# The down product as one plain fp32 matmul instead of three fp32r ones

**Trace summary.** The page is one execution under the profiler, slowest core; times in us unless marked ns, Lnnn a source line. Parts: engine busy times, 40 slices in busy tenths (PEclk is TensorE's granted clock), DMA queues, the critical chain, the costliest instruction groups (busy, mean ns, idle before and its releaser), DMA issues.

```text
span 554.1 us, 8248 instructions
## 1 busy us (share of the span) xinstructions
PE 495.1 (89%) x2680; PEld 249.5 (45%) x2680; DVE 414.5 (75%) x1283; ACT 305.2 (55%) x641; POOL 181.5 (33%) x182
## 2 busy tenths in 40 slices
PE   1699999889787808999999999999998999999996
PEld 0466556546443202333333333333343666666663
DVE  4959697947748806999999999999855678685752
ACT  3344446435334505777777777777767544444442
POOL 6465345413425200212121212121321335354443
PEclk9999999979988767999999999999999999999998
DMA  8840000300313140010101010000000000000000
GB/s 237 176 95 0 1 2 0 90 11 1 96 78 77 78 124 19 2 69 23 68 21 69 22 64 25 3 1 3 1 2 1 1 1 1 0 21 20 1 20 19
DMA packets 17647, 21.38 MB, mean 39 GB/s; under 512 B 2308, under 2 KB 15044, under 8 KB 17604
## 3 DMA queue, kind: packets, MB, share of 16 engines
q1 hardware_dynamic: 17604, 20.86, 13.2%
HBM read 12.79 MB, written 4.19 MB: 31 GB/s over the span
## 4 chain that ended last, share of the span: by engine, by line
PE 66%; DMA 7%; DVE 6%; SPq 5%; ACT 2%; POOL 2%; issue 1%; POOLq 0%; ACTq 0%; DVEq 0%
PE ps L893 11%; PE ps L880 11%; PE ps L861 10%; PE ps L698 6%; PE ps L700 5%; PE ps L699 5%; PE ps L755 4%; PE ps L742 3%; SPq L344 3%; DMA Qs<-parts 3%; DMA Qs<-srow 3%; PE ps L758 2%; PE ps L756 2%; DVE m L1191 2%; ACT pr L677 1%
## 5 line engine op out<-in xcount | busy, mean ns | idle before, releaser
L677 ACT ACTIVATE pr<-ps 128x512 f32<-128x512 f32 (+3 forms) x384 | 159.9, 496 | 73.2 <-PE ps L880 72.6
L436 POOL TENSOR_TENSOR hl<-pr,hh 128x512 fp32r<-128x512 f32 x80 | 103.2, 1290 | 131.0 <-ACT hh L525 130.9
L880 PE MATMUL ps<-Qs,Ks 128*128 128x512 bf16 (+3 forms) x384 | 116.2, 336 | 16.4 <-DMA Qs<-srow 15.6
L1195 DVE CUSTOM_DVE_ANT_0 ps<-ps,mask 128x128 f32<-128x128 f32 (+3 forms) x256 | 121.7, 501 | 10.2 <-PE ps L861 9.0
L861 PE MATMUL ps<-Ks,Qs 128*128 128x512 bf16 (+3 forms) x384 | 118.3, 337 | 12.0 <-DMA Qs<-parts 8.1
L1191 DVE TENSOR_REDUCE m<-ps 128x1 f32<-128x512 f32 x128 | 87.7, 685 | 35.7 <-PE ps L861 35.7
L476 POOL TENSOR_SCALAR_AFFINE_SELECT pr<-pr 128x512 f32<-128x512 f32 x64 | 42.2, 659 | 198.7 <-ACT pr L677 198.7
L500 ACT ACTIVATE pr<-ps 128x512 f32<-128x512 f32 x80 | 47.8, 598 | 100.0 <-PE ps L700 99.1
L1098 DVE TENSOR_TENSOR pr<-ps,pr 128x512 f32<-128x512 f32 x80 | 55.2, 689 | 59.5 <-ACT pr L500 48.8
L893 PE MATMUL ps<-pr,Vs 128*9 128x512 f32 (+3 forms) x768 | 80.8, 493 | 2.4 <-ACT pr L677 1.8
L880 PEld LDWEIGHTS ps<-Qs,Ks 128*128 128x128 bf16 x384 | 36.0, 98 | 100.3 <-ACT pr L677 67.7
(11 more groups left out here) (124 smaller groups left out, 589.3 us busy)
## 6 DMA issues: line engine op xcount, KB each, us to landing
Ks<-parts SPq DMA_DIRECT2D x16, 288.0 KB
Qs<-parts SPq DMA_DIRECT2D x48, 96.0 KB
parts<-oT SPq DMA_DIRECT2D x16, 192.0 KB, 3.3
Qs<-pads SPq DMA_DIRECT2D x1, 1792.0 KB
Ks<-pads SPq DMA_DIRECT2D x1, 1792.0 KB
out_dram<-x SPq DMA_DIRECT2D x4, 256.0 KB, 2.3
x<-in_x SPq DMA_DIRECT2D x1, 768.0 KB, 10.5
oT<-in_w_gate SPq DMA_DIRECT2D x1, 640.0 KB, 5.2
```

The lines of the kernel that those rows point to most:

```text
L436: pool.tensor_tensor(hl[:, g % 2, :], hid_h[:, g % 2, :], hh[:, g % 2, :].bitcast(F32), ALU.subtract)\
L677: act.activation(pr[:, U % NPB, h, 0:w], ps[:, st_bank(i), 0:w], ACT.Exp).then_inc(exp_done, 1)
L880: pe.matmul(ps[:, st_bank(i), 0:w], Ks[:, n, j // TC, h, (j % TC) * P:(j % TC + 1) * P], Qs[:, n, cc, h, CH - w:CH], start=True, stop=True ...
L1195: dve.tensor_tensor_reduce(out=ps[:, bank, 0:w], in0=ps[:, bank, 0:w], in1=mask[:, CH - w:CH], scale=1.0, scalar=-3e38, op0=ALU.add, op1=A ...
```

**Starting point.**

| what | before |
|---|---|
| span of the profiled execution | 554.1 us |
| busy: PE, DVE, ACT, POOL | 495.1, 414.5, 305.2, 181.5 us |
| PE busy from 430 to 500 us (second feed-forward pass) | 70.0 of 70 us |
| PE busy from 20 to 110 us (first pass) | 85.7 of 90 us |
| L755, L756, L758, the down product on PE | 80 each, mean 498, 399, 400 ns |
| L525, rounding of h on ACT | 80, mean 622 ns, 49.8 us |
| L436, rest of h on GpSimd | 80, mean 1290 ns, 103.2 us |
| PE idle before L796 for normalised tokens (DVE L1035) | 4.2 us |
| L1090, a DVE cast, at 22.14 us and at 79.17 us | 0.20 and 1.24 us |
| L436 on GpSimd at 79.07 us | 1.28 us |

**Reference program.**

```python
def _L0_ffn_ref(x, Wg, We_gate, We_up, We_down, Ws_gate, Ws_up, Ws_down, Wsg):
    ...
    gates = jax.nn.softmax(xt @ Wg.T, axis=-1)
    scores, inds = jax.lax.top_k(gates, TOP_K)
    ...
    h = jax.nn.silu(g) * u
    y_all = jnp.einsum('teh,edh->ted', h, We_down)
    ...
    shared = jax.nn.silu(xt @ Ws_gate.T) * (xt @ Ws_up.T) @ Ws_down.T
    y = y + jax.nn.sigmoid(xt @ Wsg.T) * shared
```

**Modification.** The down weights are loaded straight into the tile that the matmul reads; they and h are no longer split. One fp32 matmul per block reads h itself, DVE waits for that matmul before it writes the same buffer of h again, and the down product runs two blocks behind instead of three. At the end of the first pass the woven attention steps are moved by one place.

```diff
-        wdh = sb("wdh", [P, NF, D], F32R)
-        wdl = sb("wdl", [P, NF, D], F32R)
+        wd = sb("wd", [P, NF, D])
...
-            sp.dma_start(wd_in, w_down.rearrange("(f p) d -> p f d", p=P)).then_inc(wd_loaded, 16)
+            sp.dma_start(wd[:], w_down.rearrange("(f p) d -> p f d", p=P)).then_inc(wd_loaded, 16)
...
-            pool.wait_ge(high_parts, 4)
-            pool.tensor_tensor(wdl[:], wd_in, wdh[:].bitcast(F32), ALU.subtract).then_inc(wdl_ready, 1)
-
-            def low_h(s, g):
...
-                pool.wait_ge(s["hh_ready"], g + 1)
-                pool.tensor_tensor(hl[:, g % 2, :], hid_h[:, g % 2, :], hh[:, g % 2, :].bitcast(F32), ALU.subtract)\
-                    .then_inc(s["hl_ready"], 1)
...
-                def high_h(self, g):
...
-                    act.activation(hh[:, g % 2, :], hid_h[:, g % 2, :], ACT.Copy).then_inc(self.s["hh_ready"], 1)
...
-            high(wdh[:], wd_in, wd_loaded)
...
-                        pe.wait_ge(wdl_ready, 1)
-                    pe.wait_ge(self.s["hh_ready"], g + 1)
+                        pe.wait_ge(wd_loaded, 16)
+                    pe.wait_ge(self.s["h_ready"], g + 1)
                     if f == 0:
                         ge(pe, self.s["yT_ready"], c)
-                    y, high = ps[:, Y_BANK, :], hh[:, f % 2, :]
-                    pe.matmul(y, wdh[:, f, :], high, start=f == 0, stop=False)
-                    pe.matmul(y, wdl[:, f, :], high, start=False, stop=False)
-                    pe.wait_ge(self.s["hl_ready"], g + 1)
-                    pe.matmul(y, wdh[:, f, :], hl[:, f % 2, :], start=False, stop=f == NF - 1).then_inc(self.s["h_used"], 1)
+                    pe.matmul(ps[:, Y_BANK, :], wd[:, f, :], hid_h[:, f % 2, :], start=f == 0, stop=f == NF - 1)\
+                        .then_inc(self.s["h_used"], 1)
...
-                            self.down(c * NF + f - 3)
+                            self.down(c * NF + f - 2)
...
-                    if f == -3:
+                    if f == -2:
                         pe.wait_ge(first.s["h_ready"], NCH * NF)
                         a_turn(0, EARLY)
                         a_turn(0, EARLY + 1)
+                        a_turn(0, EARLY + 2)
...
-                    ge(dve, s["hl_ready"], g - 1)
+                    ge(dve, s["h_used"], g - 1)
                     dve.tensor_tensor(hid_h[:, f % 2, :], ps[:, c_bank(self.use, g), :], su[:, g % 3, :], ALU.mult).then_inc(s["h_ready"], 1)
```

More of the change, by code:

```diff
@@ L225, in macaron @@
         pr = sb("pr", [P, NPB, HQ, CH])
-        hh = sb("hh", [P, 2, CH], F32R)
-        hl = sb("hl", [P, 2, CH], F32R)
         hid = pr[:].rearrange("p b h t -> p (b h) t")
@@ L234, in macaron @@
         wu_in = spare0[:, EH:2 * EH].rearrange("p (f q) -> p f q", q=P)
-        wd_in = spare0[:, 2 * EH:3 * EH].rearrange("p (f d) -> p f d", d=D)
         wr_in = spare0[:, 3 * EH:3 * EH + NR]
@@ L255, in macaron @@
         low_parts = sem("low_parts")
-        wdl_ready = sem("wdl_ready")
         attn_w_loaded = sem("attn_w_loaded")
@@ L268, in macaron @@
                     "lg_psum", "lg_read", "dz_ready", "th_ready", "cp_ready", "cT_psum", "cT_ready",
-                    "g_psum", "u_psum", "c_psum", "sg_ready", "su_done", "h_ready", "hh_ready", "hl_ready",
+                    "g_psum", "u_psum", "c_psum", "sg_ready", "su_done", "h_ready",
                     "h_used",
@@ L426, in _ @@
             pool.tensor_copy(identb[:], ident[:]).then_inc(sel_done, 1)
-            pool.wait_ge(high_parts, 4)
-            pool.tensor_tensor(wdl[:], wd_in, wdh[:].bitcast(F32), ALU.subtract).then_inc(wdl_ready, 1)
-            def low_h(s, g):
-                if g < 0:
-                    return
-                pool.wait_ge(s["hh_ready"], g + 1)
-                pool.tensor_tensor(hl[:, g % 2, :], hid_h[:, g % 2, :], hh[:, g % 2, :].bitcast(F32), ALU.subtract)\
-                    .then_inc(s["hl_ready"], 1)
             def rest(k):
@@ L451, in _ @@
                         side(c - 1)
-                    low_h(s, c * NF + f - 2)
                     if f == 0 and c + 1 < NCH:
@@ L461, in _ @@
                                            pattern=[[-1, P]], channel_multiplier=1).then_inc(mask_done, 1)
-            low_h(s, NCH * NF - 2)
-            low_h(s, NCH * NF - 1)
             side(NCH - 1)
@@ L548, in run @@
                                 self.evac_cT(c)
-                            self.high_h(c * NF + f - 2)
                             after(c, f)
@@ L552, in run @@
                                 self.tanh(c + 1)
-                    self.high_h(NCH * NF - 2)
-                    self.high_h(NCH * NF - 1)
                     self.evac_y(NCH - 1)
@@ L786, in run @@
                     self.weights(NCH * NF - 1)
-                    for g in range(NCH * NF - 3, NCH * NF):
+                    for g in range(NCH * NF - 2, NCH * NF):
                         self.down(g)
```

**Forecast.** The prediction took TensorE to set the pace in the two feed-forward passes. It summed 556.9 + 13.5 (matmul) - 2.5 (start) - 3 (chunk changes) - 1.5 (pass ends) = 563.5 us, range 558.5 to 569.

**After the run.** New time over old: 1.0082, so slower.

The changed kernel took 560.39 us, the median of 4 runs (559.74 to 561.76), against 556.39 us (555.51 to 557.49) for the kernel before on the same chip: 1.0082 times as long, 95% interval 1.0059 to 1.0104. The profiled execution's span is 560.0 us against 554.1.

A forecast was written before the change was run, and what follows sets the result against it.

The forecast's parts named there:

- What the product costs: Down product on TensorE: one fp32 matmul 0.97 us against 0.80 for three, 0.17 us more in each of 80 blocks.
- That all of it lies on the path: Both feed-forward passes: TensorE sets the pace, so the extra about 13.5 us is all on the critical path.
- The strongest way to the other side: Waits at chunk changes and the first pass's last chunk swallow or return almost all of 13.5 us: about 555 us.
- What comes back from ACT and GpSimd: Of 50 us roundings and 103 us subtractions removed, most is worth nothing, with three exceptions: start, chunk changes, pass ends.
- 2.5 at the start: Start: GpSimd's 2.92 us weight subtraction stretches a tiny DVE operation ahead of first tanh and silu; about 2.5 us return.
- 3 at chunk changes: Chunk changes: GpSimd's subtractions stretch small DVE operations; where TensorE waits for normalised tokens, about 3 us back.
- 1.5 at the ends: End of each pass: the chain h, rounding, rest, product gets shorter, about 1.5 us in all.
- the matmul term: Down product in 80 blocks: the fp32 matmul adds about 13.5 us on the critical path.

**Why the prediction was right, and where its terms were off.**

The forecast was 563.5 us, slower (its terms as written add up to 563.4); measured were 560.4 us, 1.0082 times the time before (1.0059 to 1.0104). **The main cause: one plain fp32 matmul of 128x512 costs TensorE more than the three fp32r matmuls it replaces, 0.97 us against 0.80, in 80 blocks that TensorE paces; the side work that it saves was mostly off the path.** With three fp32r matmuls put back in the changed kernel, all on the same rounded h, and still no rounding on ACT and no subtraction of h, the kernel took 552.5 us, 0.9893 times the time before (0.9855 to 0.9931).

- *What the product costs.* The forecast took 0.86 us for a plain fp32 product from the q projection, added the exposed weight load, and got 0.17 us more per block, 13.5 us in all. The timeline gave 0.97 us, and in the second feed-forward pass the changed kernel lost 0.172 us per block against its version with three fp32r matmuls (6.69 us over 39 blocks). This step was right. In plain blocks the distance between blocks grew from 2.60 to 2.80 us; part of the 0.03 us beyond the product fits the second matmul behind it, which streamed 0.25 us after the first (541.54 to 541.79) instead of 0.23. The Trainium skill, "FP8 and Floating Point Precision", section TensorE Precision Notes, has true FP32 in four passes; the trace agrees in time, 0.86 us against 0.23 us for one fp32r matmul being 3.7 times, in two records per product.
- *That all of it lies on the path.* This step was off. It holds in the second pass: the changed kernel loses 8.3 us there against the kernel before, 6.7 of them by the matmul. In the first it holds only up to block 29 of the 40. There the fp32 matmul had cost 4.2 us against the version with three fp32r matmuls, at block 40 3.7 us, though 11 blocks had been added; in between TensorE waits for transfers (9.1 us with three fp32r matmuls, 7.1 us with the fp32 one). Between the passes another 1.9 us went the same way: in the attention the wait for the transfer of the shift rows was 19.4 us and 17.7 us. Of 13.5 us some 9 us reached the end of the span (560.0 against 551.2).
- *The strongest way to the other side*, that such waits would swallow almost all of it, thus happened for about a third by these two traces, and could not for the second pass, which has no such waits.
- *What comes back from ACT and GpSimd.* The forecast said 7 us: 2.5 at the start, 3 at chunk changes, 1.5 at the ends. How much came back in all is not settled. The kernel with three fp32r matmuls and without the side work was 2.9 us shorter than the kernel before by the profiled spans (551.2 against 554.1) and 3.8 to 8.1 us by the interval of the timed runs, its new order included. With the roundings and subtractions put back unread the changed kernel took 572.4 us, 10.7 us more by the spans, of which up to 3.3 us were a wait that only that variant has. Of the parts, the start came as forecast at first: between the gate products of the first and the second block the changed kernel gained 2.75 us. Its lead was 4.65 us at the third block, but only 0.77 us two blocks later. At chunk changes three waits of TensorE for normalised tokens (0.74, 1.00 and 1.00 us) vanished, about as forecast. After the last block's gate product 2.0 us came back, part of it because one more down product was done by then.
- *Luck in the sum.* By the profiled spans the matmul term was 8.8 us instead of 13.5, and all the rest gave back 2.9 us instead of 7. The two misses have opposite signs and make the 5.9 us between the spans, so that the forecast came near the measured time is in part luck.
- *What the forecast had not seen.* The product two blocks behind instead of three meets ACT's evacuation of y, its copy of the finished sum out of PSUM: 0.28 to 0.30 us at each chunk change of the second pass, 1.2 us of waits in all. And the start: without the subtractions ahead of it, GpSimd's memset of Vs moved from 32.2 to 22.6 us, onto the normalisation of the second chunk, which took 3.10 us instead of 1.11; TensorE waited 1.47 us and then got a clock of 0.56 and 0.58, the lower level of 1.2 GHz for most of 4 us. With the memset held back the clock stayed at 1.00 and the lead at block 5 was 3.4 us instead of 0.8; in the time this made no difference that could be told (1.0059, interval 1.0038 to 1.0081).

How the attention between the passes varied by up to 2 us among the kernels, though its code is the same, is explained only in part by the transfer's wait; nothing was tried for the rest.

**What to carry to other kernels.**

Price a change of number format on the pacing engine by the distance between neighbours' starts of an operation of the same shape that the trace already has, and not by the count of instructions: here one matmul for three was dearer. Work taken from engines that wait is worth only the moments at which it holds up somebody on the path; look for those row by row, and look also at what the removed work was holding back, as it will run earlier and may collide there. A stage that waits for a transfer can give an added cost back, as here about 2 us at each of two places, so sum stage by stage.

**What was new about the hardware.**

- GpSimd stretched DVE even when it only wrote: a memset of 2.01 us and one of 0.52 us stretched four operations to 3.10 us, which took 1.11 us with the memsets held back. With a subtraction running on GpSimd beside it, a cast of 128x68 took 1.22 us; in the changed kernel, without subtractions, the same cast took 0.20 us. The Trainium skill, "SBUF — State Buffer", section Who interferes with whom, says that the two engines share a port pair that one of them holds for a whole instruction, and that a DVE tensor_scalar or cast can be one that needs it; both rows agree with that.
- A short idle stretch cost more than itself: 1.47 us without a matmul, from 24.4 to 25.9 us, was followed by two stretches of 2 us at a granted clock of 0.56 and 0.58, with fp32r matmuls 0.43 us apart (27.41 to 27.84) instead of 0.23. Waits of 0.74 and 1.00 us in the kernel before were not: the fp32r matmuls behind them were 0.24 and 0.23 us apart (58.28 to 58.52, 77.22 to 77.45).
- Behind a plain fp32 matmul TensorE's weight loads started late: weight loading sat idle for 0.24 us before each of the two loads that follow it, where behind fp32r matmuls the loads started 0.23 us apart (539.23, 539.47, 539.70) and the view names no idle time.
